# Phase 1 of a fused conv and mixture-of-experts kernel: two powers and a scatter group reordered on GpSimd, Gelus and places moved in their engines' orders

## What was changed

Four reorderings in phase 1, with no work added or removed.

- POOL: of the three things between the scatters, the joint power of input and rows now stands ahead of xr's power, not behind it; the wait for `h_summed` ahead of the second group of four scatters is gone.
- ACT: Gelus 4 and 5 stand ahead of both halves of `normalise_xr`, not between them.
- DVE: `positions(p - 2)` stands ahead of xr's statistics, not behind `shift_of_r`.
- DVE: `list_blocks` is split in three parts, placed at three points instead of one, in both of its runs.

```diff
             for p in periods():            # POOL
                 if tile(p - 3):
-                    if tile(p + 1):
-                        pool.wait_ge(h_summed, p + 2)
                     scatter(p - 3, range(HALF_SUBS, SUBS))
+                if tile(p + 3) or tile(p - 1):
+                    rstd_of_x_and_t(p + 3)
                 if tile(p + 1):
                     rstd_of_r(p + 1)
-                if tile(p + 3) or tile(p - 1):
-                    rstd_of_x_and_t(p + 3)
                 if tile(p - 2):
                     scatter(p - 2, range(HALF_SUBS))
...
                 if tile(p):                # ACT
                     copy_y(p, 0)
-                if tile(r):
-                    normalise_xr(r, 0)
                 if tile(p):
                     gelu(p, 4)
                     gelu(p, 5)
                 if tile(r):
+                    normalise_xr(r, 0)
                     normalise_xr(r, 1)
                 if tile(p):
                     copy_y(p, 1)
...
+                if tile(p - 2):            # DVE
+                    positions(p - 2)
+                if p == KNOWN + 2:
+                    dve.wait_ge(base_set, KNOWN + 1)
+                    list_blocks(0, 0)
                 if tile(r):
                     dve.wait_ge(xr_summed, r + 1)
                     in_stats(LN_R, r, lambda s: mix_tok[:, s // HALF_SUBS, s % HALF_SUBS, 0:C])
...
                     take_xr(r)
                     shift_of_r(r)
                 if p == KNOWN + 3:
-                    dve.wait_ge(base_set, KNOWN + 1)
-                    list_blocks(0)
-                if tile(p - 2):
-                    positions(p - 2)
+                    list_blocks(0, 1)
                 if tile(p + 2):
                     scale_x(p + 2)
+                if p == KNOWN + 3:
+                    list_blocks(0, 2)
...
                     if u == 5 and b == 10:
                         dve.wait_ge(base_set, TILES)
-                        list_blocks(1)
+                        list_blocks(1, 0)
+                    if u == 2 and b == 11:
+                        list_blocks(1, 1)
+                    if u == 5 and b == 11:
+                        list_blocks(1, 2)
```

More of the change, by code:

```diff
@@ L923, in wide, with list_blocks @@
                 return ap.to_broadcast(shape)
-            def list_blocks(run):
+            def list_blocks(run, part):
                 def after(n):
                     dve.wait_ge(list_step, run * (LIST_STEPS + TAKEN_STEPS) + n)
[L930 to L971, removed]
@@ new lines, in list_blocks @@
+                if part == 0:
+                    dve.tensor_tensor(found[:, :], base[:, :], tau7[:, 0:TYPES], ALU.subtract).then_inc(list_step, 1)
+                    after(1)
+                    dve.scalar_tensor_tensor(over[:, :, :], in0=wide(found[:, :].unsqueeze(2), [P, TYPES, N // BLK]),
+                                             scalar=float(2 - BLK if run == 0 else 1), in1=steps512[:, :, :], op0=ALU.add,
+                                             op1=ALU.is_gt).then_inc(list_step, 1)
+                    after(2)
+                    dve.tensor_reduce(n_blk[:, 0:TYPES], over[:, :, :], AX_X, ALU.add).then_inc(list_step, 1)
@@ new lines, in list_blocks @@
+                if part == 1:
+                    after(3)
+                    dve.tensor_tensor(rest[:, :], n_blk[:, :], taken[:, :], ALU.subtract).then_inc(list_step, 1)
+                    after(4)
+                    dve.tensor_tensor_scan(last_blk[:, :], ones[:, 0:TYPES + 1], rest[:, :], 0.0, ALU.mult, ALU.add).then_inc(list_step, 1)
+                    after(5)
+                    dve.tensor_tensor(first_blk[:, :], last_blk[:, :], rest[:, :], ALU.subtract).then_inc(list_step, 1)
+                    after(6)
+                    dve.tensor_scalar(nth[:, :], first_blk[:, :], -1.0, part_no[:, run:run + 1], ALU.mult, ALU.add).then_inc(list_step, 1)
+                    after(7)
+                    dve.tensor_tensor(mine[:, :], nth[:, :], rest[:, :], ALU.is_lt).then_inc(list_step, 1)
+                    after(8)
+                    dve.scalar_tensor_tensor(mine[:, :], in0=nth[:, :], scalar=0.0, in1=mine[:, :], op0=ALU.is_ge,
+                                             op1=ALU.mult).then_inc(list_step, 1)
+                    dve.tensor_tensor(shifted[:, :], nth[:, :], taken[:, :], ALU.add).then_inc(list_step, 1)
@@ new lines, in list_blocks @@
+                if part == 2:
+                    after(10)
+                    dve.scalar_tensor_tensor(vec[:, 0, :], in0=shifted[:, :], scalar=float(BLK), in1=tau7[:, :], op0=ALU.mult,
+                                             op1=ALU.add).then_inc(list_step, 1)
+                    after(11)
+                    dve.tensor_tensor(picked[:, :, :], vec[:, :, :], wide(mine[:, :].unsqueeze(1), [P, 3, TYPES + 1]),
+                                      ALU.mult).then_inc(list_step, 1)
+                    after(12)
+                    dve.tensor_reduce(blk[:, :], picked[:, :, :], AX_X, ALU.add).then_inc(list_step, 1)
+                    after(13)
+                    if run == 1:
+                        dve.wait_ge(list_saved, 32)
+                    dve.tensor_copy(blk_i[:, :], blk[:, :]).then_inc(list_step, 1)
+                    dve.tensor_tensor(pair_1h[:, :, :], wide(expert_cols[:, :].unsqueeze(1), [P, 2, EXPERTS]),
+                                      wide(blk[:, 1:3].unsqueeze(2), [P, 2, EXPERTS]), ALU.is_equal).then_inc(list_step, 1)
+                    if run == 0:
+                        dve.tensor_scalar(first_soon[:, :], first_blk[:, :], float(SOON), None, ALU.min).then_inc(list_step, 1)
+                        after(16)
+                        dve.scalar_tensor_tensor(taken[:, :], in0=last_blk[:, :], scalar=float(SOON), in1=first_soon[:, :],
+                                                 op0=ALU.min, op1=ALU.subtract).then_inc(list_step, 1)
+                    else:
+                        dve.tensor_scalar(pad_at[:, :], base[0:1, :], 1.0, None, ALU.add).then_inc(pads_placed, 1)
```

## What the kernel has to compute

```python
# x: (16, 56, 56, 96) float32; windows of 7 x 7 positions; EXPERTS = 4, two chosen; HID = 384
def conv_ref(x, A, Bm, Cm, ...):
    w = windows(x)                              # (windows, 49, 96)
    w = ln(w, ln1_w, ln1_b)
    xs = w @ Bm
    h_0 = xs_0;  h_t = xs_t + h_(t-1) @ A       # 49 steps, one after the other
    xr = h @ Cm
    y = ln(xr, ln2_w, ln2_b)
    return xr + gelu(y @ W1 + b1) @ W2 + b2

x = x + conv_ref(ln_c(x), ...)
t = ln_t(x)                                     # layernorm without weights
probs = softmax(t @ gate_w + gate_b)            # 4 experts, the top 2 kept and rescaled
out = x + sum_e masked_e * (gelu(t @ w1_e + b1_e) @ w2_e + b2_e)
```

## Where the time went without the edit

| what | value |
|---|---|
| device time, median of 3 runs | 1870.0 us (1868.61 to 1870.57) |
| span of the profiled execution | 2018.7 us |
| busy, share of the span | PE 93%, DVE 76%, ACT 73%, POOL 69% |
| POOL, power of input and rows (L511) | 53 times, mean 2716 ns |
| POOL, one scatter of rows (L522) | 392 times, mean 986 ns |
| granted PE clock, 500 to 700 us / 300 to 500 us | 0.94 / 0.98 of full speed |

### Its profile

How to read it: one execution, slowest core, us unless ns; L and a number is a source line. 1 busy time by engine, 2 the same in 40 slices (tenths; PEclk the granted TensorE clock), 3 DMA queues, 4 the chain that set the end, 5 groups by cost and what they waited for, 6 DMA issues and landing times.

```text
span 2018.7 us, 35592 instructions
## 1 busy us (share of the span) xinstructions
PE 1868.9 (93%) x8486; PEld 1266.7 (63%) x8486; DVE 1528.0 (76%) x6498; ACT 1472.7 (73%) x2823; POOL 1387.6 (69%) x1097
## 2 busy tenths in 40 slices
PE   5988898898988898898999799999999999999997
PEld 3545555554545455554577577777777777777775
DVE  6787778777777778777688677777777777777775
ACT  2666566665656566656699688998888888888886
POOL 3466666666666667666677678888777777777776
PEclk9999999999999899999999899999999999999999
DMA  6253323333333333332466666677666766766663
GB/s 178 87 151 103 111 88 114 94 111 91 107 89 112 92 107 111 96 99 62 154 200 200 218 194 213 208 219 214 207 202 200 213 201 202 211 209 211 199 205 101
DMA packets 139737, 312.03 MB, mean 155 GB/s; under 512 B 35066, under 2 KB 43925, under 8 KB 139530
## 3 DMA queue, kind: packets, MB, share of 16 engines
q1 hardware_dynamic: 104424, 249.10, 42.2%
q0 software_dynamic: 32000, 58.87, 8.4%
q10 hardware_dynamic: 3106, 1.78, 0.4%
HBM read 243.43 MB, written 67.19 MB: 154 GB/s over the span
## 4 chain that ended last, share of the span: by engine, by line
PE 49%; POOL 26%; issue 23%; DVE 1%; ACT 1%; DMA 0%; POOLq 0%; ACTq 0%; DVEq 0%
POOL sorted_rows L522 17%; PE mix_ps L1291 7%; PE mix_ps L1293 7%; PE mix_ps L1292 7%; POOL rstd_xt L511 7%; PE up_ps L1277 4%; PE turn_ps L1277 4%; PE up_ps L1278 4%; PE turn_ps L1278 4%; PE up_ps L1279 3%; PE turn_ps L1279 3%; PE tok_ps L1302 3%; PE y_ps L1214 2%; POOL rows L519 1%; PE y_ps L1166 0%
## 5 line engine op out<-in xcount | busy, mean ns | idle before, releaser
L573 POOL DMA_INDIRECT out<-out_sb,idx x412 | 436.3, 1059 | 242.9 <-DVE out_sb L1074 127.5
L1033 DVE TENSOR_TENSOR g_lo<-g,g_hi 128x512 fp32r<-128x512 f32 x618 | 422.2, 690 | 197.1 <-ACT g_hi L702 127.9
L522 POOL DMA_INDIRECT sorted_rows<-rows,pos x392 | 386.6, 986 | 155.8 <-issue 102.6
L1166 PE MATMUL y_ps<-g,d_mlp 128*100 128x512 f32 x588 | 325.3, 651 | 72.4 <-ACT g L633 72.3
L702 ACT CAST g_hi<-g 128x512 fp32r<-128x512 f32 x618 | 381.5, 617 | 13.1
L549 POOL TENSOR_TENSOR ex<-euler,rows 128x16 f32<-128x16 f32 x103 | 307.7, 2987 | 0.6
L1291 PE MATMUL mix_ps<-g_hi,ew 128*96 128x512 f32 x618 | 245.0, 396 | 0.5 <-issue 0.3
L1293 PE MATMUL mix_ps<-g_lo,ew 128*96 128x512 f32 x618 | 244.7, 396 | 0.0
L1292 PE MATMUL mix_ps<-g_hi,ew 128*96 128x512 f32 x618 | 244.1, 395 | 0.0
L498 POOL TENSOR_TENSOR rstd_r<-var_eps,neg_half 128x8 f32<-128x8 f32 x49 | 81.8, 1669 | 213.5 <-DVE var_eps L815 213.5
L633 ACT ACTIVATE g<-up_ps 128x512 f32<-128x512 f32 x294 | 161.7, 602 | 77.9 <-PE up_ps L1159 67.3
(11 more groups left out here) (185 smaller groups left out, 4009.7 us busy)
## 6 DMA issues: line engine op xcount, KB each, us to landing
ew<-expert_w SPq DMA_DIRECT2D x206, 384.0 KB
ew<-expert_w SPq DMA_DIRECT2D x206, 288.5 KB
rows<-sorted_rows SPq DMA_DIRECT2D x103, 394.0 KB
x_in<-in_x SPq DMA_DIRECT2D x49, 384.0 KB, 3.1
x_raw_t<-in_x_chan SPq DMA_DIRECT2D x49, 384.0 KB
rstd_t<-rstd_rows SPq DMA_DIRECT2D x49, 384.0 KB
out<-out_sb,idx POOLq DMA_INDIRECT x412
sorted_rows<-rows,pos POOLq DMA_INDIRECT x392
```

The lines of the kernel that those rows point to most:

```text
L522: pool.indirect_dma_start(out=sorted_rows[:, :], out_offset=bass.IndirectOffsetOnAxis(ap=pos[:, r, s:s + 1], axis=0), in_=rows[:, r, s, :] ...
L573: pool.indirect_dma_start(out=out_rows, out_offset=bass.IndirectOffsetOnAxis(ap=idx[:, r, s:s + 1], axis=0), in_=out_sb[:, r, s, :], in_of ...
L1033: dve.tensor_tensor(g_lo[:, n % PART_RING, :], g[:, n % G_RING, :], f(g_hi[:, n % PART_RING, :]), ALU.subtract).then_inc(lo_done, 1)
L1166: pe.matmul(y_ps[0:CG, :], d_mlp[:, k, :], g[:, n % G_RING, :], start=(k == 0), stop=(k == KB - 1)).then_inc(down_done, 1)
```

## A guess before measuring

Phase 1 was taken as bound by a loop, not one engine, at 19.65 us a period. Gains of 1.1 us surely, up to 2.7, were taken as 1.5 us x 48 = 72 us: 1800 us, range 1752 to 1858.

## Measured

The kernel needs nearly the same time, 0.25% less.

| kernel | median us | against before |
|---|---|---|
| before (8 runs) | 1869.42 (1868.54 to 1870.57) | |
| after (8 runs) | 1863.44 (1862.22 to 1867.02) | ratio 0.9975, 95% interval 0.9966 to 0.9984 |

The change gains 6.0 us, 0.32% by the medians, where 70 us were forecast.

The account below looks back on a forecast made before the run.

Parts of the forecast that it names:

- The third size of the sum: PE, phase 1: transposes can follow xr's normalisation directly once the down products come earlier; up to 2.7 us a period.
- Gelus ahead of the normalisation: ACT, phase 1: two Gelus (1.09 us) fit idle time before shift_r; normalisation ends about 1.1 us sooner a period.
- Places ahead of xr's statistics: DVE, phase 1: places fill time in which DVE waits, and free the PE's 1.3 us wait a period.
- GpSimd's order: POOL, phase 1: joint power (2.7 us) moves into the wait for xr's variance, scatters start earlier; alone gives little.
- The split lists: DVE: the list of blocks in three parts acts twice and is worth under 2 us.
- The way to the other side: ACT: shift_r precedes unit 5's products, Gelus hold the normalisation 0.5 us a period; about 1895 us; slower by over 0.2%: 0.13.

## Review

### Why the forecast of 1800 us was wrong

**What decided the outcome.** The change gains 6 us because the list of blocks, worked out in one piece, held up the kernel twice, and in three parts it hardly does. In phase 1 the three periods around it went from 53.95 to 49.73 us; in phase 2 a PE gap of 2.3 us, with the granted clock at 0.91 over 20 us, vanished. With the list split alone the kernel took 1863.9 us, as fast as with the whole change (1863.4), and the changed kernel with the list in one piece took 1873.5 us, slower than before (1869.5). By the traces, the changed kernel was 2.8 us behind when the first list came, for its second and third periods were 1.3 us longer together and its ordinary ones 0.02 us each. It gained 4.2 us there, began the second list 2.7 us ahead, and ended 6.2 us ahead: 3.5 us came from the second list on.

**The step that failed: the waits were read from an execution that the timed runs do not repeat.** The forecast took a period of 19.65 us and in it 1.7 us of ACT's wait for shift_r, 1.3 us of PE's for the places and PE's for the Gelus, and summed 1.5 us a period to 72 us. That profile had a span of 2018.7 us, the timed runs 1870. The 8% were seen and set aside as a matter of scale; but they lay almost all in phase 1 (143 of 151 us), just where the waits were read. A second profile of the same kernel, with a span of 1867.6 us, has a period of 16.54 us, ACT's wait at 0.7 us in 800 us instead of 70.6, PE's for the places at 3.8 instead of 54.5, and PE's for the Gelus at 12.5 instead of 105.9. In the first one VectorE stood 102 us in 800 in waits whose source the trace does not name (2.5 us a period, ahead of a variance or of xr's statistics), and none in the second, and where these are absent the waits that the forecast priced are absent too. The third size of the sum, up to 2.7 us for late transposes, came from four down products that took 3.52 us "with waits". They were not waiting: PE ran them at a granted clock of 0.50, behind 1.08 us of idle time, and in the second profile they took 1.96 us. What caused VectorE's waits stays open: they begin in the fourth period of one of two profiles of that kernel, no profile of a changed kernel has them, and no timed run was as long.

**Gelus ahead of the normalisation (1.1 us a period "surely").** Half of this step holds: the down products no longer wait for their Gelus, a wait of 12.5 us in 800 before. The other half, idle time of ACT that the Gelus would fill, was in the first profile only. With the Gelus moved alone the time went from 1869.2 to 1864.0 us, the period from 16.54 to 16.45 us. PE has no gaps at 16.45, and VectorE, with its wait for xr's power, holds 16.32; with six matmuls a period left out the period stayed at 16.32 us whether the Gelus stood ahead or not.

**Places ahead of xr's statistics ("fill time in which VectorE waits").** That idle time was in the first profile only. At the timed pace VectorE gets to the statistics last, and the places put them off by 1.1 us after PE has the sums: with the places moved alone the kernel took 1902.4 us, 33 more, and with the Gelus ahead as well 1872.8 us.

**GpSimd's order ("off the loop, this alone gives little").** Moved alone it cost 70 us (1938.9 us): eight scatters wait for the places, the joint power follows them, and xr's power stands behind it, a loop of 18.13 us. Early places break that loop: 1900.0 us with both, and with the Gelus as well about where it was before (1873.5 us, the list in one piece). So the parts mend one another, and an ordinary period went from 16.54 to 16.56 us.

**The split lists ("under 2 us").** Mis-sized: 5.6 us alone. The period with the list took 20.87 us against 16.54; in the profile that the forecast read it took 23.76 against 19.2 to 19.3 of the periods ahead of it, so its cost could be read there.

**The way to the other side**, Gelus that hold the normalisation up for 0.5 us a period: its condition was met, its price was not. In a period with the Gelus moved alone, shift_r was ready at 513.31 us, unit 5's products at 514.36, and the normalisation began at 514.89. But PE was busy with the down products until 517.1 us and went on to the transposes with hardly a gap, and that kernel was 5.2 us faster.

### What to carry to other kernels

Before a wait is priced, compare the profiled span with the timed runs; if they differ by more than the effect sought, find the stage in which they differ, and profile again before reading waits there. Where two engines each fill a period to within 2%, here PE, and VectorE with its one wait for GpSimd, moving a wait paid at most 0.1 us a period; only work taken from both did more (1859 to 1824 us with some taken from each), and work that runs once but in one piece is worth a look of its own. Parts of a reordering are to be timed alone: here two of them cost 33 and 70 us, and the better kernel (1859.3 us, Gelus and split lists alone) is the one that leaves those two out.

### What the runs showed of the hardware

A GpSimd scatter issued while VectorE scales x (one 96x1024 product of two SBUF operands, 2.02 us) took 2.66 us instead of 0.96: it started at 501.12, VectorE's product ended at 502.81, and the scatter at 503.78, 0.97 us later, its whole length. With GpSimd's order moved alone a 0.20 us operation (128x8, VectorE's product beside it) was stretched to 1.94 us, and ended 0.08 us after VectorE's product. On average over all scatters that is 1154 ns after, 981 before (page lines: count, busy us, mean ns, idle), after:

```profile
L522 POOL DMA_INDIRECT sorted_rows<-rows,pos x392 | 452.3, 1154 | 116.7 <-issue 102.4
```

and before, second profile:

```profile
L522 POOL DMA_INDIRECT sorted_rows<-rows,pos x392 | 384.4, 981 | 137.1 <-issue 89.2
```

The Trainium skill, page "SBUF — State Buffer", section "SBUF: two separate sides", states that VectorE and GpSimd share one port pair as an exclusive lock, also for a VectorE operation with two SBUF inputs beside a GpSimd one that reads SBUF, and that the loser blocks until the other ends. The trace agrees for these two: the scatter's 2.66 us are the 1.69 left of the product and then a whole scatter. It does not agree for the joint power. In the kernel before, second profile, that ran from 498.26 us, and the same product began beside it at 499.54; neither was held up, the power at 2.89 us (2.94 where no such product ran) and the product at 2.03.
